# A two-bank head, a re-ordered body and a split last tile in a fused state-mixing and int8 FFN kernel

## What was changed

In the head each transposed tile of block 0 is written to two banks: ScalarE applies gamma and beta straight into the high part from one, VectorE in place in the other, and subtracts there. The variance's epsilon add moves from GpSimd to ScalarE. Block 1's x load is issued after two of the four gathers, and its diagonal is built ahead of the first low half of w_in on GpSimd; two runs of filler products go. All engines' orders change through the body, with blocks overlapped more deeply; no product of the computation is added or dropped, save the second transposes of block 0. For the last tile VectorE rounds q, the two halves of its transpose go to two banks and are copied by ScalarE and VectorE, and the store of 128 rows becomes two of 64 on two queues.

```diff
             sp.dma_start(win[:, 0, 0], t_in["win"][:, 0, 0]).then_inc(in_win[0][0], 16)
             sp.dma_start(win[:, 0, 1], t_in["win"][:, 0, 1]).then_inc(in_win[0][1], 16)
+            sp.wait_ge(gathered, 1)
+            sp.dma_start(xrow[:, 1], x_dram[1]).then_inc(in_x[1], 16)
             sp.wait_ge(zeroed, 1)
             sp.wait_ge(state_done, 1)
             conditioning(2, 0, 2)
-            sp.wait_ge(gathered, 1)
-            sp.dma_start(xrow[:, 1], x_dram[1]).then_inc(in_x[1], 16)
+            sp.wait_ge(gathered, 2)
             sp.dma_start(win[:, 1, 0], t_in["win"][:, 1, 0]).then_inc(in_win[1][0], 16)
             sp.dma_start(win[:, 1, 1], t_in["win"][:, 1, 1]).then_inc(in_win[1][1], 16)
             sp.dma_start(wout[:, :, :], t_in["wout"]).then_inc(in_wout, 16)
             sp.dma_start(xrow[:, 2], x_dram[2]).then_inc(in_x[2], 16)
...
                 sp.dma_start(out_dram[b], xrow[:, b]).then_inc(out_done, 16)
-            for t in range(TILES):
-                sp.wait_ge(out_last, t + 1)
-                sp.dma_start(out_dram[LAST][:, t, :], xrow[:, LAST, t, :]).then_inc(out_done, 16)
-            sp.wait_ge(out_done, 16 * (LAST + TILES))
+            sp.wait_ge(out_last, 1)
+            sp.dma_start(out_dram[LAST][:, 0, :], xrow[:, LAST, 0, :]).then_inc(out_done, 16)
+            sp.wait_ge(out_last, TILES)
+            sp.dma_start(out_dram[LAST][:P // 2, 1, :], xrow[:P // 2, LAST, 1, :]).then_inc(out_done, 16)
+            sp.wait_ge(out_done, 16 * (LAST + TILES + 1))
...
-                for k in range(KD):
-                    last = nc.tensor.transpose((bank_o, bank_z[1])[t][:, 0, k * P:(k + 1) * P],
-                                               xn[:, t, k * P:(k + 1) * P], ident[:, :])
-                last.then_inc(xnt0_ps, 1)
+                for part, ready in (((bank_o, bank_z[1])[t], xnt0_ps), ((bank_z[0], bank_g[1])[t], xnt0_copy)):
+                    for k in range(KD):
+                        last = nc.tensor.transpose(part[:, 0, k * P:(k + 1) * P], xn[:, t, k * P:(k + 1) * P],
+                                                   ident[:, :])
+                    last.then_inc(ready, 1)
...
                 u = parts(b)[n]
-                if b == LAST and n == 0:
+                if n == 0 and b > 0:
                     pe.wait_ge(xam_done, b)
...
+
+            def q_transpose_last():
+                pe.wait_ge(f1_done, LAST - 1)
+                pe.wait_ge(qf_second, 1)
+                for part, k, ready in ((bank_y, 1, qt_second), (bank_z[1], 0, qt_ps)):
+                    nc.tensor.transpose(part[:, 0, :].bitcast(F16)[:, 0:P], qf_last[:, k * P:(k + 1) * P],
+                                        ident16[:, :]).then_inc(ready, 1)
+
+            def ffn_last():
+                pe.wait_ge(qt_done, BLOCKS + 1)
+                mm(bank_z[1][:, 1, :], qt[:, 0, P:N], wqb[:, 0, :], start=True, stop=False)
+                pe.wait_ge(qt_copied, 1)
+                mm(bank_z[1][:, 1, :], qt[:, 1, P:N], wqb[:, 1, :], start=False, stop=True).then_inc(f_ps, 1)
...
-                keep_warm(11)
+                keep_warm(13)
 
             warm_up()
             mix_first(0)
             mix_first(1)
+            decay_transpose()
             keep_warm(4)
             xn_transpose_first(0)
-            keep_warm(2)
             xn_transpose_first(1)
-            decay_transpose()
             mix(1)
-            keep_warm(4)
             w_in_gate(0, 0)
             w_in_z(0, 0)
+            w_in_z(0, 1)
             xn_transpose(1)
             w_in_gate(0, 1)
-            w_in_z(0, 1)
             w_in_gate(1, 0)
             mix(2)
             w_in_z(1, 0)
+            w_in_gate(1, 1)
+            w_in_z(1, 1)
+            xn_transpose(2)
             w_out(0, 0)
-            w_in_z(1, 1)
             w_out(0, 1)
...
+            project(6)
+            lora_b(6)
+            q_transpose(5)
+            w_out(7, 1)
             ffn(5)
-            w_out(7, 1)
-            project(6)
             x1_transpose(7, 0)
-            lora_b(6)
+            q_transpose(6)
             x1_transpose(7, 1)
             lora_a(7, 0)
+            ffn(6)
+            lora_a(7, 1)
             project(7, 0)
-            lora_a(7, 1)
             lora_b(7, 0)
-            q_transpose(6)
             project(7, 1)
             lora_b(7, 1)
-            ffn(6)
             q_transpose(7, 0)
-            q_transpose(7, 1)
             ffn(7, 0)
-            ffn(7, 1)
+            q_transpose_last()
+            ffn_last()
...
-            def affine_second():
-                dve.wait_ge(in_gb, 16)
-                dve.wait_ge(xnt0_ps, 2)
+            def affine_first(t):
+                if t == 0:
+                    dve.wait_ge(in_gb, 16)
+                dve.wait_ge(xnt0_copy, t + 1)
...
-                    part = bank_z[1][:, 0, k * P:(k + 1) * P]
+                    part = (bank_z[0], bank_g[1])[t][:, 0, k * P:(k + 1) * P]
                     last = nc.vector.tensor_scalar(part, part, gb[:, k:k + 1], gb[:, KD + k:KD + k + 1],
...
+                last.then_inc(xng0_done, 1)
 
             def xn_low_first(t):
+                dve.wait_ge(xng0_done, t + 1)
                 dve.wait_ge(xnhi0_done, t + 1)
                 rows = slice(t * P, (t + 1) * P)
                 nc.vector.tensor_tensor(
-                    xnt_lo[:, 0, :, rows], (bank_o, bank_z[1])[t][:, 0, :].rearrange("p (k n) -> p k n", k=KD),
+                    xnt_lo[:, 0, :, rows], (bank_z[0], bank_g[1])[t][:, 0, :].rearrange("p (k n) -> p k n", k=KD),
                     xnt_hi[:, 0, :, rows].bitcast(F32), ALU.subtract).then_inc(xnlo0_done, 1)
 
...
+                if n == TILES - 1:
+                    dve.wait_ge(yinv_done, b + 1 + n)
+                    nc.vector.tensor_scalar(qf_last[:, :], y_bank(b, u)[:, n, :], yinv[:, cut], ROUND,
+                                            ALU.mult, ALU.add).then_inc(qf_second, 1)
 
             def rescale(b, n=0):
...
+            def q_copy_second():
+                dve.wait_ge(qt_second, 1)
+                nc.vector.tensor_scalar(qt[:, 1, P:N], bank_y[:, 0, :].bitcast(F16)[:, 0:P], -ROUND, None,
+                                        ALU.add).then_inc(qt_copied, 1)
+
...
+            decay_weights()
+            diagonal_first(0)
             dma_states()
-            diagonal_first(0)
-            decay_weights()
             diagonal_first(1)
             head_stats_first(0)
             head_stats_first(1)
+            decay_columns()
             normalise_first(0)
             normalise_first(1)
-            affine_second()
+            affine_first(0)
             xn_low_first(0)
+            affine_first(1)
             xn_low_first(1)
-            decay_columns()
             head_stats(1)
-            x_plus_h_first(0)
+            win_low(1, 1)
+            gate_clip(0, 0)
             x_plus_h(1)
-            gate_clip(0, 0)
+            z_clip(0, 0)
             win_low(1, 0)
-            win_low(1, 1)
-            z_clip(0, 0)
+            z_silu(0, 0)
+            combine(0, 0)
+            xn_low(1)
+            z_clip(0, 1)
...
             row_scale(7, 0)
             row_scale(7, 1)
-            rescale(6)
+            q_copy_second()
             rescale(7, 0)
+            finish_last(0)
             rescale(7, 1)
-            finish_last(0)
             finish_last(1)
...
-            def affine_first():
-                act.wait_ge(in_gb, 16)
-                act.wait_ge(xnt0_ps, 1)
-                for k in range(KD):
-                    part = bank_o[:, 0, k * P:(k + 1) * P]
-                    last = nc.scalar.activation(part, part, ACT.Identity,
-                                                bias=gb[:, KD + k:KD + k + 1], scale=gb[:, k:k + 1])
-                last.then_inc(xnt0_first, 1)
+            def variance_first(t):
+                if t == 0:
+                    act.wait_ge(consts, 5)
+                act.wait_ge(mv0_done, t + 1)
+                nc.scalar.activation(vareps[:, t:t + 1], meanvar[:, t, 1:2], ACT.Identity,
+                                     bias=lneps[:, 0:1]).then_inc(ve0_done, 1)
...
-                    act.wait_ge(xnt0_first, 1)
-                else:
-                    act.wait_ge(xnt0_second, 1)
+                    act.wait_ge(in_gb, 16)
+                act.wait_ge(xnt0_ps, t + 1)
                 rows = slice(t * P, (t + 1) * P)
-                nc.scalar.copy(xnt_hi[:, 0, :, rows], (bank_o, bank_z[1])[t][:, 0, :]
-                               .rearrange("p (k n) -> p k n", k=KD)).then_inc(xnhi0_done, 1)
+                for k in range(KD):
+                    last = nc.scalar.activation(
+                        xnt_hi[:, 0, k, rows], (bank_o, bank_z[1])[t][:, 0, k * P:(k + 1) * P], ACT.Identity,
+                        bias=gb[:, KD + k:KD + k + 1], scale=gb[:, k:k + 1])
+                last.then_inc(xnhi0_done, 1)
...
+                act.wait_ge(qt_ps, BLOCKS + 1)
```

(442 more changed lines are left out.)

1 line of the change is left out of this document (removed).

## The computation

```python
h = einsum('bct,bcd->bdt', x, weights[conditions])              # mix
xn = layernorm(h) * gamma + beta
z, gate = split(einsum('bsd,ed->bse', xn, W_in), 2)             # w_in
o = z * sigmoid(clip(z)) * softmax(-dt) * silu(clip(gate))
x1 = x + einsum('bse,de->bsd', o, W_out) + h                    # w_out
y = einsum('btd,od->bto', x1, W) + adapter(x1)                  # project, lora
q, scale = per_token_quant_int8(y)
out = x1 + float16(einsum('bsk,nk->bsn', q, weight) * scale * w_scale + bias)   # ffn
```

## The kernel as it stood

| what | value |
|---|---|
| median of 3 runs | 134.91 us (134.62 to 135.73) |
| the profiled execution | 134.99 us, span 133.2 us |
| TensorE matmul busy | 124.4 us, 93% |
| VectorE, GpSimd, ScalarE busy | 100.5, 80.6, 73.1 us |
| chain that ended last | PE 82%, DVE 7%, DMA 4%, POOL 3% |
| 64 to 74 us of the span | PE 10.00, DVE 8.07, ACT 5.99, POOL 6.07 us busy |
| first product of w_in starts at | 14.35 us |
| VectorE's last add starts at | 130.49 us |

### Its profile

One profiled execution on the slowest core, in us unless ns is written; L12 is line 12 of the kernel. 1 busy time (PEld: TensorE's weight loads), 2 busy tenths in 40 slices (PEclk: granted clock), 3 DMA queues, 4 the chain that ended last, 5 costly groups with the idle time before them and its releaser, 6 DMA issues.

```text
span 133.2 us, 2825 instructions
## 1 busy us (share of the span) xinstructions
PE 124.4 (93%) x964; PEld 119.2 (89%) x964; DVE 100.5 (75%) x233; ACT 73.1 (55%) x137; POOL 80.6 (61%) x95
## 2 busy tenths in 40 slices
PE   6888999999999999999999999999999999999830
PEld 6777999999899999999999999999999999899710
DVE  3166869999996999489498849884997767975573
ACT  1934496938248736376266807781667363813540
POOL 7879458892365494726585846586466855663070
PEclk9999999999999999999999999999999999999995
DMA  3608717201501101103004020000200020002004
GB/s 80 189 14 198 253 42 182 71 6 54 133 3 38 51 6 53 39 4 82 8 5 159 0 79 5 0 0 18 69 0 0 0 79 5 0 0 79 0 0 158
DMA packets 9265, 7.19 MB, mean 54 GB/s; under 512 B 3555, under 2 KB 8483, under 8 KB 9252
## 3 DMA queue, kind: packets, MB, share of 16 engines
q1 hardware_dynamic: 8688, 6.89, 17.8%
q10 hardware_dynamic: 436, 0.07, 0.3%
q0 software_dynamic: 128, 0.07, 0.2%
HBM read 4.93 MB, written 2.10 MB: 53 GB/s over the span
## 4 chain that ended last, share of the span: by engine, by line
PE 82%; DVE 7%; DMA 4%; POOL 3%; issue 1%; ACT 1%; DVEq 0%; POOLq 0%
PE ps_g L286 6%; PE ps_g L347 6%; PE ps_g L287 6%; PE ps_z L287 5%; PE ps_z L347 5%; PE ps_z L286 5%; PE ps_o L286 5%; PE ps_o L287 5%; PE ps_o L385 5%; PE ps_h L325 5%; PE ps_y L454 4%; PE ps_h L332 2%; DMA wcond<-in_wcond,widx 2%; PE ps_y L290 2%; PE ps_a L415 2%; PE ps_y L291 2%
## 5 line engine op out<-in xcount | busy, mean ns | idle before, releaser
L1289 POOL TENSOR_TENSOR o_lo<-o,o_hi 128x512 fp32r<-128x512 f32 x15 | 19.3, 1287 | 22.4 <-ACT o_hi L1066 22.4
L1285 POOL TENSOR_TENSOR gsilu<-gclip,gsig 128x512 f32<-128x512 f32 x16 | 20.7, 1293 | 8.9 <-ACT gsig L1056 8.8
L679 DVE TENSOR_SCALAR gclip<-ps_g 128x512 f32<-128x512 f32 x16 | 11.0, 688 | 10.7 <-PE ps_g L347 10.7
L286 PE MATMUL ps_g<-xnt_hi,win_hi 128*128 128x256 f32 x66 | 17.9, 294 | 0.0
L287 PE MATMUL ps_g<-xnt_hi,win_lo 128*128 128x256 f32 x66 | 17.1, 282 | 0.0
L286 PE MATMUL ps_z<-xnt_hi,win_hi 128*128 128x256 f32 x62 | 17.1, 297 | 0.0
L1056 ACT ACTIVATE gsig<-gclip 128x512 f32<-128x512 f32 x16 | 10.1, 632 | 12.0 <-DVE gclip L679 12.0
L287 PE MATMUL ps_z<-xnt_hi,win_lo 128*128 128x256 f32 x62 | 16.1, 282 | 0.0
L1066 ACT CAST o_hi<-o 128x512 fp32r<-128x512 f32 x15 | 9.3, 619 | 11.8 <-DVE o L703 11.8
L286 PE MATMUL ps_o<-wout_hi,o_hi 128*128 128x256 f32 x60 | 15.7, 292 | 0.0
L1307 POOL TENSOR_TENSOR f<-f,fbias 128x512 f16<-128x512 f32 x7 | 9.0, 1292 | 10.6 <-DVE f L774 10.6
(11 more groups left out here) (189 smaller groups left out, 355.1 us busy)
## 6 DMA issues: line engine op xcount, KB each, us to landing
xrow<-in_x SPq DMA_DIRECT2D x8, 256.0 KB, 2.8
out<-xrow SPq DMA_DIRECT2D x7, 256.0 KB, 2.2
win<-in_win SPq DMA_DIRECT2D x4, 256.0 KB, 4.3
wdiag<-in_wcond SPq DMA_DIRECT2D x48, 4.0 KB, 1.5
wout<-in_wout SPq DMA_DIRECT2D x1, 512.0 KB, 6.8
wc<-in_wc SPq DMA_DIRECT2D x1, 256.0 KB, 3.9
out<-xrow SPq DMA_DIRECT2D x2, 128.0 KB, 2.0
la<-in_la SPq DMA_DIRECT2D x1, 128.0 KB, 2.8
```

The lines of the kernel that those rows point to most:

```text
L286: mm(dst, stat[0], mov[0], start=start, stop=False, **kw)
L679: nc.vector.tensor_scalar(gclip[:, p], bank_g[p][:, :, :], 15.0, -15.0, ALU.min, ALU.max).then_inc(gclip_done[p], 1)
L1285: nc.gpsimd.tensor_tensor(gsilu[:, p], gclip[:, p], gsig[:, p], ALU.mult).then_inc(gsilu_done[p], 1)
L1289: nc.gpsimd.tensor_tensor(o_lo[:, p], o[:, p], o_hi[:, p].bitcast(F32), ALU.subtract).then_inc(olo_done[p], 1)
```

## Timing with the edit

The kernel now needs 2.8% more time.

| kernel | median us | runs | against the kernel before (95% interval) |
|---|---|---|---|
| before | 134.94 | 134.62 to 135.73 | |
| changed | 138.87 | 137.79 to 139.60 | 1.028 (1.0201 to 1.0359) |

The kernel became 3.9 us slower. Its profiled execution took 139.47 us, with a span of 137.6 us against 133.2 before.

A forecast was written before the change was run, and what follows sets the result against it. The prediction took TensorE to bound the body and summed 134.9 - 0.6 (head) - 0.4 (last add) - 0.3 (copies, split store) + 0.4 (ffn) + 0.1 (gaps) = 134.1; allowing the head somewhat more, it said 133.9 us, 132.6 to 135.0.

The forecast's parts named there:

- The body is bound by TensorE, and a new order can only open gaps, 0.1 us of them: Middle stretch: TensorE busy 10.00 of 10.00 us with the same products; reordering cannot shorten it and may add 0.1 us.
- The way to slower was VectorE's fixed order, 0.3 us in each of eight blocks, to 136.4 us: Body: deeper interleaving makes TensorE wait on VectorE once per block, ending near 136.4 us; slower by over 1% given 0.11.
- The head wins 1.7 us and keeps 0.6: Head: first w_in starts near 12.6 instead of 14.35, 1.7 us sooner; 0.6 us kept, as TensorE then waits for block 1.
- The last add, 0.4 us back: Tail: the last block's f add, 0.85 us beside GpSimd's add, gives back 0.4 us because block 6 finishes earlier.
- A split store, part of an estimated 0.3 us: Tail: two copies side by side and a split store together save an estimated 0.3 us.
- The FFN of block 6 ahead of the last products costs 0.4 us: Tail: block 6's ffn, some 0.4 us of TensorE, now stands ahead of the last products and adds that time.

## Afterwards

### Why the prediction was wrong

133.9 us was forecast, with a range of 132.6 to 135.0, and 138.87 us was measured. **The main cause is a load that was not in the sum at all.** The change moved the load of the adapter indices on SyncE's queue behind eight small loads, which take 8.35 us to issue. VectorE's fixed program has the mask made from these indices ahead of the low part of block 2's normalised x, as it had before; but the new order lets TensorE start block 2's first gate at 30.71 instead of 36.62 us. TensorE stood 3.0 us for that low part and then ran 3.40 us at half clock. With that one load moved back the kernel took 134.63 us, 0.9979 of the kernel before (0.9953 to 1.0005): the line is worth 4.2 us, more than the 3.9 us lost, and by that interval the rest of the change is worth between nothing and 0.6 us. With the load left late and only the mask placed behind the low part, the kernel took 135.19 us, 0.56 us more than with the load back: without the wait the late load leaves little of the loss. That it was the new order, and not the late load alone, that made the mask's old place harmful is read from the two traces: in the kernel before the mask began at 32.78, later than the 30.9 at which the late load lands. No run put the late load into the old order.

Point by point:

- *The body is bound by TensorE, and a new order can only open gaps, 0.1 us of them.* The first half held: with the load back, TensorE was busy for 10.00 of 10.00 us between 24 and 34 us in the new order. The 0.1 us was the step that failed: one gap of 3.0 us and the half clock behind it cost 4.2 us. The sum had no term for the order of the loads that the body reads.
- *The way to slower was VectorE's fixed order, 0.3 us in each of eight blocks, to 136.4 us.* The engine was right and the mechanism was not: it was one wait of 3.0 us in one block, made by a late load, and TensorE's clock made it dearer. With filler products in the wait, which left it as long as it was, the clock stayed full and the kernel took 137.66 us, so standing still cost another 1.2 us in clock, a size that four executions of each kernel give only roughly.
- *Part of the length of the wait* came from VectorE's two mask operations, 1.15 and 1.18 us beside GpSimd's products; with the load back they took 0.18 and 0.32 us, when GpSimd was idle. No run took this apart from the late load.
- *The head wins 1.7 us and keeps 0.6.* The first w_in came 2.1 us sooner, the fourth piece of w_in 1.4 us sooner, and TensorE did wait for block 1's transposes, 0.57 us. But in the two profiles the mix of block 2, behind the same products, starts at 22.29 after and 22.21 before: there the head kept nothing. In the executions profiled with the load back it started at 22.45 and, with one store as well, at 21.61, so single executions differ by more than the term, and its true size stays open. What was left out is that w_in's other low halves wait on VectorE too; one of them took 1.45 us at 17.55.
- *The last add, 0.4 us back.* Right, and for the reason given: it takes 0.42 instead of 0.85 us, and GpSimd's add of block 6 ended at 130.94, ahead of it at 133.16. From the start of the last row maximum to the end of the last add it is 5.24 us before and 4.66 after, 0.58 us back, copies included.
- *A split store, part of an estimated 0.3 us.* Wrong in sign. With one store of 128 rows instead of two of 64, the load moved back in both, the kernel took 133.99 instead of 134.63 us.
- *The FFN of block 6 ahead of the last products costs 0.4 us.* No run tried it alone. With the load back the last row maximum starts at 125.71 against 125.67 before, which is what the head, the FFN and the gaps came to together in these two executions; with one store as well it started at 124.81. So the 134.63 us with the load back, inside the forecast's range, bears out the last add but not the other terms.

### What to carry to other kernels

Where each engine has a fixed program, an operation that waits for a load holds up everything behind it in that program (here VectorE stood 1.63 us). After any re-ordering, list for every first reader of a load when the queue issues that load, when the program reaches the reader, and when the engine that bounds the kernel wants what stands behind it; a place that was harmless in the old order need not be so in the new one. A queue full of small transfers (here 1.04 us to issue each 4 KB piece) is part of the schedule. A wait of the engine that bounds the kernel can cost more than its length, and splitting a last store over two queues has to be measured from the last result to the end.

### What the runs showed of the hardware

**A short VectorE operation can last as long as GpSimd's.** A 128x64 conversion took 0.18 us with GpSimd idle and 1.15 us beside it. GpSimd's product ran from 30.81 for 1.27 us, to 32.08, and VectorE's conversion, begun at 30.98, ended at 32.13:

```profile
30.81 1.27 POOL L1322 TENSOR_TENSOR gsilu<-gclip,gsig 128x512 f32<-128x512 f32 x1 [2.14 <-ACT gsig L1084]
```

The kernel before has the same: the mask operation at 33.00 took 1.40 us, to 34.40, beside a GpSimd product from 33.06 to 34.35. The Trainium skill, "SBUF — State Buffer", section "Who interferes with whom", says that VectorE in some modes and GpSimd share one pair of ports, and that whichever has it keeps it for its whole instruction while the other fully blocks. These rows agree in that the short operation ends within 0.1 us of the long one; in the second pair VectorE's operation is recorded as starting 0.06 us first and is the one that takes long.

**Standing still was followed by half the clock.** After 2.99 us without a product TensorE's granted clock was 0.50, 1.2 of 2.4 GHz, from 34.40 to 37.80, and TensorE worked all through it before the clock was full again; with products in the wait it was 1.00. The Trainium skill, "TensorE: Matmul & The Clock Gate", Part 1, section "What's actually happening", tells of these two levels and that activity releases the lower one; the trace agrees in both. Of the four timed executions of the changed kernel the fastest, 137.79 us, has the highest mean clock, 0.985, and the slowest, 139.60 us, has 0.973; but 138.26 us came at 0.974, so the clock does not account for all of their spread.

**Two half stores landed later than one whole.** 64 KB on each of two queues landed 2.0 and 2.3 us after issue, 128 KB on one 1.7 us, and 1.8 us in the kernel before. The Trainium skill, "DMA: Bandwidth & Descriptors", section "Issuing engines are not separate DMA queues", says that transfers of all issuing engines run on the same 16 DMA engines and interleave. It fits that nothing was won; how the 0.6 us loss divides between issue (0.56 against 0.35 us) and transfer no run here shows.
